# Two graph layers and the experts in one program, layer 2 beginning with the pair whose counts are resident

### What is the reference?

```python
for l in range(2):
    x_res = x
    h = x @ W[l]
    agg = segment_sum(norm[:, None] * h[src], dst, num_segments=N) + b[l]
    x = relu(agg + x_res @ resW + resb)
...
rh = relu(features @ router_w1 + router_b1)
expert_logits = softmax(rh @ router_w2 + router_b2)
top_w, top_i = top_k(expert_logits, 2)
routing_weights = softmax(top_w)
h1 = relu(einsum('bsd,edh->bseh', features, expert_w1) + expert_b1)
h2 = relu(einsum('bseh,ehf->bsef', h1, expert_w2) + expert_b2)
expert_out = einsum('bsef,efo->bseo', h2, expert_w3) + expert_b3
combined = sum(take_along_axis(expert_out, top_i) * routing_weights)
```

### What does the change do?

The blocks of layer 1 and of layer 2 with the experts become functions, one for each engine, that run one after the other in a single program block. Layer 2 takes pair 23 first, whose counts still lie in buffer 1 from layer 1; then pairs 0 to 22, then 24. Its sums run chunk by chunk for both tiles, and the turn and the products of layer 1's last tile stand between the chunks. All seven chunks of `parts` are reloaded from layer 1's end on, each once its matmuls have read it; the last tile's messages are written to their place in `parts` and are not stored. The held expert weights are loaded in twelve halves, one in each of the first twelve steps, ScalarE waits for them once ahead of step 12, and the weights of six or seven more blocks come from HBM. Buffers are laid over each other so that both layers' tiles fit at once.

```diff
+                for c in range(tiles // CHUNK):
+                    at = slice(c * CHUNK, min((c + 1) * CHUNK, tiles - 1))
+                    for o in range(2):
+                        sp.wait_ge(update.parts_stored[o], 16 * len(range(o, at.stop, 2)))
+                    sp.wait_ge(chunk_free, c + 1)
+                    sp.dma_start(parts[:, at, :], parts_table[:, at, :]).then_inc(chunk_back[c], 16)
+                    if c == 2:
+                        update.store_next(sp, tiles - 2, 1)
...
+        LAST_TURN_AT, LAST_PRODUCTS_AT = (0, 1), (1, 0)
...
+        HELD = pairs - 2
+
+        def pair_of(i):
+
+            return HELD if is_at(i, 0) else i if is_at(i, LAST_PAIR) else i - 1
...
+            def sync(sp):
+                def pair(i, j, b, last):
+                    if not is_at(i, 0):
+                        if is_at(i, 1):
+                            sp.wait_ge(before.sums_ready, tiles)
+                        else:
                             sp.wait_ge(update.sums_ready, 2 * i - 2)
...
+                        sp.dma_start(counts[:, 1 - b, :, :].rearrange("p s n -> p (s n)"),
+                                     counts_table[bass.ds(pair_of(i), 1), :, :].rearrange("a p n -> p (a n)")).then_inc(counts_back[b], 16)
...
+                def first_sums(pe):
+
+                    def unit(o, s, lhs, rhs):
+                        return nc.tensor.matmul(bank[half_bank + o][:, 0:2 * dim], lhs, rhs, start=s == 0, stop=s == tiles)
 
                     for c in range(tiles // CHUNK):
...
+                        pe.wait_ge(chunk_back[c], 16)
+                        for o in range(2):
+                            if c == 0:
+                                pe.wait_ge(before.sums_out, tiles - 1 + (o == 0))
+                            for s in range(c * CHUNK, (c + 1) * CHUNK):
+                                if s == tiles - 1 and o == 0:
+                                    pe.wait_ge(before.high_ready, tiles)
+                                    pe.wait_ge(before.middle_ready, tiles)
+                                unit(o, s, counts[:, 1, s, o * P:(o + 1) * P], parts[:, s, :])
+                            if (c, o) == LAST_TURN_AT:
+                                before.turn(pe, tiles - 1, 0)
+                            if (c, o) == LAST_PRODUCTS_AT:
+                                before.products(pe, tiles - 1, 0)
+                    for o in range(2):
+                        unit(o, tiles, ident_h[:, :], parts[:, HELD * 2 + o, :]).then_inc(update.sums_ready, 1)
...
+            COPIES = 2 * SB
+            HALF_W = W_COLS // 2
...
-                def hold(self, sp, e):
-                    sp.dma_start(held[:, e, :], expert_pack[e]).then_inc(held_loaded, 16)
+                def hold(self, sp, n):
+                    e, part = n // 2, slice(n % 2 * HALF_W, (n % 2 + 1) * HALF_W)
+                    sp.dma_start(held[:, e, part], expert_pack[e, :, part]).then_inc(held_loaded, 16)
...
-                            if isinstance(b, int) and b + 2 + WB < LOADED:
+                            if isinstance(b, int) and b + 1 < COPIES:
                                 self.first_weights(sp, b + 2, k + 2)
...
-                            if isinstance(b, int) and b < experts:
+                            if isinstance(b, int) and b < 2 * experts:
                                 self.hold(sp, b)
...
-                        if isinstance(b, int) and b == LOADED:
-                            act.wait_ge(held_loaded, 16 * experts)
...
-                        if not (isinstance(b, int) and b < LOADED) and not (last and k >= SB):
+                        if not (isinstance(b, int) and b < COPIES + 4 - n) and not (last and k >= SB):
...
                     steps(0)
                     steps(1)
+                    act.wait_ge(held_loaded, 32 * experts)
                     with act.Fori(2, BLOCKS // SB - 1) as r:
```

More of the change, by code:

```diff
@@ L132, in add_res @@
             dve.wait_ge(self.x2_ready if self.last else self.x1_ready, T - 1)
-        nc.vector.scalar_tensor_tensor(self.layer_sum[:, o, :], self.sums[:, o, :], self.dis_back[:, bass.ds(T, 1)], self.res_tile[:, o, :],
+        nc.vector.scalar_tensor_tensor(self.layer_sum[:, o, :], self.sums[:, o, :], self.dis_back[:, bass.ds(tile, 1)], self.res_tile[:, o, :],
                                        ALU.mult, ALU.add).then_inc(self.sum_ready, 1)
@@ L310, in make_ranks, with begin_at @@
         dve.wait_ge(self.rank_made, self.experts)
+    def begin_at(self, dve, pair):
+        self.nc.vector.tensor_scalar(self.tokens[:, :], self.tokens[:, :], float(pair * 2 * P), None, ALU.add).then_inc(self.rank_made, 1)
+        dve.wait_ge(self.rank_made, self.experts + 1)
     def row_stats(self, dve, x2_ready, i, b, o):
@@ L511, in open_scope, with carver, carve @@
             scopes.append(ExitStack())
+        def carver(flat):
+            used = [0]
+            def carve(shape, dt):
+                n = math.prod(shape[1:]) * (4 if dt in (F32, I32) else 2) // 4
+                v = flat[:, used[0]:used[0] + n]
+                used[0] += n
+                v = v if dt == F32 else v.bitcast(dt)
+                dims = dict(zip("abcd", shape[1:]))
+                names = " ".join(dims)
+                return v.rearrange(f"p ({names}) -> p {names}", **dims)
+            return carve
         def close_scope():
@@ L584, in gnn_moe_kernel @@
         parts = sb("parts", [P, tiles, 2 * dim], F16)
+        counts = sb("counts", [P, 2, tiles, 2 * P], F16)
         open_scope()
@@ L1363, in gnn_moe_kernel, with sum_units @@
         half_bank = 2
-        def sum_units(pe, counts, b, i, lo, hi, sums_out, sums_ready, first, chunk_back=None, chunk_free=None):
+        def sum_units(pe, b, i, pair, lo, hi, sums_out, sums_ready, first, chunk_free=None):
             for n in range(lo, hi):
@@ L1377, in sum_units @@
                 else:
-                    lhs, rhs = ident_h[:, :], parts[:, bass.ds(i * 2 + o, 1), :].rearrange("p a d -> p (a d)")
+                    lhs, rhs = ident_h[:, :], parts[:, bass.ds(pair * 2 + o, 1), :].rearrange("p a d -> p (a d)")
                 mm = nc.tensor.matmul(acc[:, 0:2 * dim], lhs, rhs, start=s == 0, stop=s == tiles)
@@ L1436, in count_and_sum @@
             per_step = STEP // QUAD
[L1437 to L1441, removed]
+            keys = carve([P, 2, 2, P], BF16)
+            rows_lo = carve([P, 2, STEP // 2, P, 2], BF16)
+            rows_hi = carve([P, 2, STEP // 2, width, 2], BF16)
             def there(T):
@@ L1637, in count_and_sum, with tensor, build, sum_pair @@
-            close_scope()
+            def tensor(pe):
+                def build(q, i, first):
+                    r, u0 = divmod(q * QUAD, STEP)
+                    if u0 == 0:
+                        pe.wait_ge(onehots_made, i * steps + (r + 1))
+                    if not (first and q < 4):
+                        pe.wait_ge(quad_out, i * quads + (q - 3))
+                    for u in range(QUAD):
+                        at = (u0 + u) // 2
+                        mm = nc.tensor.matmul(bank[4 + q % 4][:, u * width:(u + 1) * width], rows_lo[:, r % 2, at, :, u % 2],
+                                              rows_hi[:, r % 2, at, :, u % 2], start=True, stop=True)
+                    mm.then_inc(quad_ready, 1)
+                def sum_pair(i, b, first, last=False):
+                    pe.wait_ge(quad_out, i * quads + quads)
+                    units = LAST_UNITS if last else UNITS
+                    for q in range(quads):
+                        if not last:
+                            build(q, i + 1, False)
+                        sum_units(pe, b, i, i, q * units // quads, (q + 1) * units // quads, update.sums_out, update.sums_ready, first,
+                                  chunk_free=chunk_free if last else None)
+                        if q == 4 and there(i * 2 - 1):
+                            update.turn(pe, i * 2 - 1, 1)
+                        if q == 6 and there(i * 2 - 1):
+                            update.products(pe, i * 2 - 1, 1)
+                        if q == 20 and not last:
+                            update.turn(pe, i * 2, 0)
+                        if q == 22 and not last:
+                            update.products(pe, i * 2, 0)
+                for q in range(quads):
+                    build(q, 0, True)
+                sum_pair(0, 0, True)
+                sum_pair(1, 1, False)
+                with pe.Fori(1, pairs // 2) as j:
+                    sum_pair(j * 2, 0, False)
+                    sum_pair(j * 2 + 1, 1, False)
+                sum_pair(pairs - 1, 0, False, last=True)
@@ new lines, in vector, with rows_of_step, sums, pair @@
+            def vector(dve):
+                def rows_of_step(r, i, b, first):
+                    if not (first and r < 2):
+                        dve.wait_ge(quad_ready, i * quads + (r - 1) * per_step)
+                    nodes_of = slice(r * STEP, (r + 1) * STEP)
```

(177 more changed lines are left out.)

649 lines of the change are left out of this document (237 added, 412 removed).

### What does the profiler show before the change?

One profiled execution on the slowest core, in us unless ns is written; L12 is line 12 of the kernel. 1 busy time (PEld: TensorE's weight loads), 2 busy tenths in 40 slices (PEclk: granted clock), 3 DMA queues, 4 the chain that ended last, 5 costly groups with the idle time before them and its releaser, 6 DMA issues. The chain is left out here.

```text
span 1939.1 us, 35405 instructions
## 1 busy us (share of the span) xinstructions
PE 1827.0 (94%) x11170; PEld 1121.9 (58%) x11170; DVE 1121.8 (58%) x2788; ACT 865.3 (45%) x1840; POOL 339.8 (18%) x347
## 2 busy tenths in 40 slices
PE   4787999999999999999969999999999997999996
PEld 3576555555555555555424445444444476888885
DVE  7777666666666666666414444444444565664553
ACT  2367556565555555555402222222222233565652
POOL 1581000000000000000001111111111122333333
PEclk9898999999999999999979999999999998999998
DMA  7268999889998989996555555554445484323441
GB/s 231 77 123 136 335 282 337 282 292 294 285 280 265 293 307 334 329 334 221 217 217 180 181 193 193 194 187 176 176 176 181 174 267 179 99 85 112 139 136 58
DMA packets 133679, 414.84 MB, mean 214 GB/s; under 512 B 13429, under 2 KB 81483, under 8 KB 127336
## 3 DMA queue, kind: packets, MB, share of 16 engines
q1 hardware_dynamic: 87208, 250.13, 36.9%
q0 software_dynamic: 45392, 160.65, 28.5%
q10 hardware_dynamic: 1008, 3.21, 0.4%
HBM read 160.22 MB, written 262.20 MB: 218 GB/s over the span
## 5 line engine op out<-in xcount | busy, mean ns | idle before, releaser
L1379 PE MATMUL bank<-parts,counts 128*128 128x512 f16 x2401 | 643.4, 378 | 0.0
L1379 PE MATMUL bank<-parts,counts_again 128*128 128x512 f16 x2401 | 540.8, 381 | 18.0 <-DMA counts_again<-counts_table 18.0
L1543 ACT ACTIVATE counts<-bank 128x392 f16<-128x392 f32 x800 | 394.8, 497 | 313.8 <-PE bank L1459 307.0
L1379 PEld LDWEIGHTS bank<-parts,counts_again 128*128 128x128 f16 x2401 | 234.2, 99 | 288.4 <-issue 17.4
L595 DVE TENSOR_TENSOR rows_lo<-pair_keys,iota_lo 128x2048 bf16<-128x2048 bf16 x200 | 245.0, 1225 | 239.4 <-PE bank L1459 239.3
L1459 PEld LDWEIGHTS bank<-rows_hi,rows_lo 128*128 128x128 bf16 x3200 | 229.2, 99 | 204.2 <-issue 27.3
L1459 PE MATMUL bank<-rows_hi,rows_lo 128*128 128x98 bf16 x3200 | 279.6, 211 | 11.5 <-DVE rows_hi L595 10.7
L1379 PEld LDWEIGHTS bank<-parts,counts 128*128 128x128 f16 x2401 | 192.5, 96 | 103.5 <-issue 1.1
L595 DVE TENSOR_TENSOR rows_hi<-pair_keys,iota_hi 128x1568 bf16<-128x1568 bf16 x200 | 193.7, 968 | 0.0
L454 POOL DMA_INDIRECT first_rows<-route_rows,route_spot_i x49 | 47.8, 976 | 602.7 <-DVE tokens L445 594.7
L1395 ACT ACTIVATE middle<-bank 128x256 f32<-128x256 f32 x98 | 37.3, 380 | 214.4 <-PE bank L1379 214.4
(11 more groups left out here) (262 smaller groups left out, 1846.7 us busy)
## 6 DMA issues: line engine op xcount, KB each, us to landing
counts_table<-counts SPq DMA_DIRECT2D x25, 3136.0 KB, 14.9
counts_again<-counts_table SPq DMA_DIRECT2D x24, 3136.0 KB, 11.8
first_rows<-zero_rows POOLq DMA_DIRECT2D x3, 10530.0 KB, 58.9
second_rows<-zero_rows POOLq DMA_DIRECT2D x3, 10449.0 KB, 69.7
first_out<-zero_rows POOLq DMA_DIRECT2D x3, 10368.0 KB, 53.4
res_tile<-res_table SPq DMA_DIRECT2D x98, 128.0 KB, 8.8
first_rows<-zero_rows POOLq DMA_DIRECT2D x1, 10270.0 KB, 61.0
second_rows<-zero_rows POOLq DMA_DIRECT2D x1, 10191.0 KB, 68.0
```

What stands on the lines that cost most here:

```text
L1379: mm = nc.tensor.matmul(acc[:, 0:2 * dim], lhs, rhs, start=s == 0, stop=s == tiles)
L1543: nc.scalar.activation(counts[:, b, :, :].rearrange("p s (o n) -> p o s n", o=2)[:, :, :, q * QUAD:(q + 1) * QUAD], bank[4 + q % 4][:, 0:Q ...
```

### How fast was the old version?

| | |
|---|---|
| median of 3 runs | 1938.76 us (1938.3 to 1941.24) |
| the profiled execution | 1941.19 us, span 1939.1 us, mean granted TensorE clock 0.975 |
| TensorE matmuls busy | 1827.0 us, 94% |
| VectorE busy | 1121.8 us, 58% |
| ScalarE busy | 865.3 us, 45% |
| GpSimd busy | 339.8 us, 18% |
| DMA | 414.84 MB, mean 214 GB/s |

### Did it help?

New time over old: 0.9833, so faster.

The changed kernel took 1908.4 us (median of 8 runs, 1905.88 to 1909.96), the kernel before on the same chips 1940.96 us; the ratio is 0.9833 (95% interval 0.9822 to 0.9844), 32.6 us less.

What follows compares the result with a forecast made beforehand. The prediction took TensorE, 94% busy, to bound the kernel. From 1938.8 us it subtracted 21 us at the layer boundary and 10.5 us at the experts, giving 1907 us, range 1899 to 1917.

Steps and rivals of the forecast that it cites:

- TensorE sets the end: Whole kernel: TensorE, 94% busy over the span, bounds the time; the change acts where it stands still longest.
- the two gains add up: Layer boundary and experts: savings of 21 us and about 10.5 us are both subtracted from 1938.8 us.
- The border, forecast at 21 us: Between layers: starting on resident counts with parts reloaded early ends the first pair 23 us earlier, less 2 us allowed.
- a late chunk of messages: Layer boundary: allowance of 2 us for a reloaded chunk of parts arriving late, lowering 23 us to 21.
- 0.236 us for a matmul: First pair of layer 2: 100 matmuls at 0.236 us each, 23.6 us.
- the last tile's turn and products: Layer 1's last tile, now in between the first pair's matmuls of layer 2: about 3.5 us.
- The experts, forecast at 10.5 us: Wait for held expert weights: 12.7 us lost before; halves over twelve steps gain about 10.5 us.
- The last half: Held weights, issued one block ahead: lands in an estimated 4 us, overlapped but for 1 to 3 us.
- The sum: Whole kernel: 1938.8 - 21 - 10.5 = 1907 us.
- The halves: Held expert weights over twelve steps: half of a 9.1 us expert load, with less traffic beside it, estimated at 4 us.
- The way to a slower time: First twelve steps: full transfer engines make each wait, 54 us against 33.7 saved, 1959 us; slower given 0.03.
- 33.7 us: Saving set against the 54 us of waits over twelve steps in the slower case.

### Why was the prediction right in its direction and sum, and where its terms were off?

The main cause of the 32.6 us is that TensorE no longer stands still between the layers. In the kernel before it waited there 18.0 us in all for transfers that could start only behind the program's border, and ran the first pair's matmuls partly at half clock. From layer 1's last matmul to layer 2's second pair took 51.4 us, in the changed kernel 26.0, which is 25.4 us less. The experts give 9.5 us more in the traces, 8.2 of which come back when their part is undone, and layer 1 itself ended 1.6 us later.

- **TensorE sets the end, and the two gains add up.** Right. With only the experts' part undone the kernel took 1916.43 us, its ratio to the kernel before 0.9893 against 0.9833, and its wait of 10.7 us at the held weights came back while the border stayed short.
- **The border, forecast at 21 us.** The mechanism was right, the size 4 us too small. The forecast allowed 2 us for a late chunk of messages; all chunks, issued from 954 us on, were there in time. It took 0.236 us for a matmul from a stretch that the slow clock still touched; undisturbed they took 0.218. And it took 3.5 us for the last tile's turn and products, which took 0.38 + 1.88 us at full clock. A wait of 0.93 us for the sums ahead of the second pair, which it did not have, goes against this.
- **What exactly of the border counted.** The forecast named the resident counts and the early reload in one breath. The runs show that they are worth most together. With the program border alone put back, the counts still resident and the messages reloaded as early, the stretch grew by 8.3 us. With the resident counts fetched again but no border it grew by 3.7 us, and by 2.5 us of low clock behind it; the first pair's own fetch was hidden but for 0.33 us. With the border and the fetch behind it, it grew by 22.0 us, since TensorE then stood 16.65 us for the first chunk. Reloading three chunks of the messages behind the border as well made it no longer (19.8 us). So a border is dear above all where a load can start only behind it; the last 5.6 us to the kernel before are accounted for only by reading the code.
- **The experts, forecast at 10.5 us.** The mechanism was right, the size too large: 9.5 us in the traces, of which only the 8.2 belong to the experts' loads. The last half landed 3.80 us after its issue, forecast at 4, and TensorE waited 2.98 us, at the upper end of the forecast 1 to 3. The term left out is what follows: the first eight matmuls took 3.65 us instead of 1.89, a half clock once more, as the profile before had shown behind its longer wait.
- **The sum was closer than its terms, and that is luck.** A border 4 us too small and experts 2 us too large partly cancel, and a later wait of 1.5 us, which the forecast did not name, was gone as well, by a cause that stays open.
- **The halves.** The forecast credited them with less traffic. All twelve landed after 6.0 us in the median; only the last, with no block's weights issued beside it, took 3.80. With whole experts in six steps and the wait at step 12 TensorE did not wait for them at all, and in the one trace of each the experts took 4.2 us less than in the changed kernel, though the times of the two kernels overlap. It is the place of the wait that helps: with whole experts and the wait at block 9 the same kernel took 1916.43 us, with the wait at step 12 and the blocks up to there loaded from memory 1902.37. The last of twelve halves is issued one block ahead of the wait and brings part of the wait back.
- **The way to a slower time,** that halves and more weights from memory would starve each step, did not happen: the DMA share was 0.95 between 1600 and 1620 us, and but for the one wait of 2.98 us no matmul waited for weights. Even whole experts at a share of 1.03 and 393 GB/s left none waiting. (The 33.7 us that it set against this count the whole loss at the experts as saved; the forecast's own gains are 31.5.)

The clock at the border can be read directly, first in the kernel before, then in the changed one (window, length, busy us of PE, PEld, DVE, ACT and POOL, granted clock, DMA share, GB/s):

```profile
960.00:980.00 20.00, 8.16 (x28) 2.89 (x27) 2.47 (x15) 2.02 (x5) 0.00 (x0) 0.69 0.74 281
...
960.00:980.00 20.00, 18.98 (x86) 8.58 (x84) 2.48 (x16) 2.02 (x5) 0.00 (x0) 1.00 1.00 398
```

In the kernel before, where TensorE was busy for 8.16 of these 20 us, the granted clock was 0.69 of full speed in the mean, and 1.00 in the changed kernel; full speed is 2.4 GHz, the lower level 1.2 GHz. The Trainium skill (TensorE: Matmul & The Clock Gate, Wait — 56ns, not 53.3ns?) gives 215.7 ns from start to start for 512 columns at the upper level; the trace agrees, with 989.94 - 973.33 = 16.61 us from the first of the 77 matmuls to the one behind them, 215.7 ns each.

### What carries over to other kernels?

A border between two program parts cost 8.3 us here even with the first data behind it resident or on the way: 2.8 us of standing still at the border, the rest a tail that nothing overlapped and matmuls at a lower clock behind it. Where a load could also start only behind the border, the two together cost 22.0 us. So begin the next part with data that is still resident and let its reloads run while the part before it ends. A wait for prefetched data belongs several steps behind the issue of the last piece: smaller pieces spread up to the wait leave the last one late. And price a wait together with what follows it, since a restart at half clock can add most of 2 us.

### Not expected of the hardware

Nearly the same wait was not followed by the same clock. Five kernels with the same scheme for the experts (the changed one, and four in which only the program border and the loads of the first pair were altered) waited 2.92 to 3.12 us at the held weights. Behind 2.98 us the changed kernel's next eight matmuls took 3.65 us, behind 3.06 us, with the border alone put back, 3.40, and behind 3.12 us, with the counts fetched and no border, 2.50, the next such group then 2.67. But behind 2.92 us, with the border and the fetch of the first pair's counts behind it, they took 1.97, full speed, and 1.97 as well behind 3.05 us, with three chunks of the messages loaded behind the border too:

```profile
1651.93 1.97 PE L2189 MATMUL bank<-y_t,counts 128*128 128x256 f32 x8 [2.92 <-ACT y_t L2261]
...
1644.73 1.97 PE L2194 MATMUL bank<-y_t,counts 128*128 128x256 f32 x8 [3.05 <-ACT y_t L2266]
```

The Trainium skill (TensorE: Matmul & The Clock Gate, What's actually happening) says that the slow stretch differs from run to run for one kernel. Here five kernels with one trace each differ; no run shows it for one kernel.

A small transfer did not come ahead of a large one on another queue. With the border and the fetch of the counts behind it, 448 KB, issued on ScalarE's queue 0.02 us after 3136 KB on SyncE's, landed after 13.9 us, and the 3136 KB after 13.4. ScalarE's queue had one more store of 128 KB ahead of it, issued at 976.26 us. Between 982.3 and 986 us each of the two queues moved 63 packets, but SyncE's were 1.58 MB and ScalarE's 0.09: in these traces, where both queues had work, they took turns by packets and not by bytes. In the kernel before, between 983 and 991 us, it was 347 packets of SyncE's against 350, with 2.19 and 1.10 MB.
